# A graph network on one core: transposes and small products of two linear layers, by fours of node blocks

### What does this kernel compute?

```python
# layer 1
mean = agg / jnp.maximum(cnt, 1.0)[:, None]
return mean @ W_l.T + b_l + x @ W_r.T
...
# layer 2: m is the sum of the messages of each node
gi = m @ w_ih.T + b_ih
gh = features @ w_hh.T + b_hh
i_r, i_z, i_n = jnp.split(gi, 3, axis=-1)
h_r, h_z, h_n = jnp.split(gh, 3, axis=-1)
r = jax.nn.sigmoid(i_r + h_r)
z = jax.nn.sigmoid(i_z + h_z)
n = jnp.tanh(i_n + r * h_n)
h_new = (1.0 - z) * n + z * features
```

### What was edited?

Transposes take the 32 columns of four blocks at once, 128x128, seven per linear part in two banks, as t3's do. `catT` then holds four blocks in its four groups of 32 rows. The weights are stored four times, once per row group, laid out on the host, so there are 15 weight loads and not 18. Products go through the row groups in turn, each with a PSUM bank of its own (0 to 3), and one semaphore tells VectorE that all are done. VectorE reads the four banks in two instructions in layer 1 and in four in layer 2.

```diff
-        l1_w = sb("l1_w", [2 * D, D])
+        l1_w = sb("l1_w", [P, D])
-        gate_w = sb("gate_w", [2 * D, 4 * D])
+        gate_w = sb("gate_w", [P, 4 * D])
...
-            def transpose_out(step, n, base):
-                for g in range(XPOSE):
-                    c = 128 * len(four(g))
-                    evacuate(f"{step}_xpose{g}", catT[0:n, 512 * g:512 * g + c],
-                             bank(f"{step}_xpose{g}")[0:n, 0:c], catT_ready, base + g + 1)
+            def transpose_out(step, base):
+                for g in range(2):
+                    k, n = 4 * g, P * min(4, QUADS - 4 * g)
+                    evacuate(f"{step}_xpose{g}", catT[:, P * k:P * k + n], bank(f"{step}_xpose{g}")[:, 0:n], catT_ready, base + g + 1)
...
-                 (l1_w[0:D, :], a["W_rT"]), (l1_w[D:2 * D, :], a["W_lT"]),
+                 (l1_w[:], a["l1_w"]),
...
-                 (gate_w[0:D, 0:2 * D], a["w_hhT"][:, 0:2 * D]), (gate_w[0:D, 3 * D:4 * D], a["w_hhT"][:, 2 * D:3 * D]),
-                 (gate_w[D:2 * D, 0:3 * D], a["w_ihT"]),
+                 (gate_w[:], a["gate_w"]),
...
-            empty("l1_linear", lambda b: V.tensor_tensor(y[:].rearrange("p h d -> p (h d)"), b[:, 0:HI * D],
-                                                         agg[:].rearrange("p h d -> p (h d)"), ALU.add))
+            dve.wait_ge(linear_filled, 1)
+            whole = HI // ROW_GROUPS * ROW_GROUPS
+            sums = psum[:, 0:ROW_GROUPS, 0:QUADS * D].rearrange("p k (g d) -> p g k d", d=D)
+            V.tensor_tensor(y[:, 0:whole, :].rearrange("p (g k) d -> p g k d", k=ROW_GROUPS), sums[:, 0:QUADS - 1],
+                            agg[:, 0:whole, :].rearrange("p (g k) d -> p g k d", k=ROW_GROUPS), ALU.add)
+            link(V.tensor_tensor(y[:, whole:HI, :], sums[:, QUADS - 1, 0:HI - whole, :], agg[:, whole:HI, :], ALU.add))
...
-            for g in range(GATES):
-                n = min(8, HI - 8 * g)
-                empty(f"l2_gates{g}", lambda b: V.tensor_tensor(
-                    gates[:, 8 * g:8 * g + n, :], b[:, 0:n * 4 * D].rearrange("p (h c) -> p h c", h=n),
-                    gate_b[:].unsqueeze(1).to_broadcast([P, n, 4 * D]), ALU.add))
+            dve.wait_ge(linear_filled, 2)
+            for k in range(ROW_GROUPS):
+                n = len(range(k, HI, ROW_GROUPS))
+                link(V.tensor_tensor(gates[:, k:HI:ROW_GROUPS, :], psum[:, k, 0:n * 4 * D].rearrange("p (h c) -> p h c", h=n),
+                                     gate_b[:].unsqueeze(1).to_broadcast([P, n, 4 * D]), ALU.add))
...
-            def transpose(step, n):
-                for g in range(XPOSE):
+            def transpose(step):
+
+                for g in range(2):
                     b = start(f"{step}_xpose{g}")
+                    for k in range(min(4, QUADS - 4 * g)):
+                        blocks_of = cat[:, four(4 * g + k)[0]:four(4 * g + k)[-1] + 1, :].rearrange("p h c -> p (h c)")
+                        rows_of = GROUP_ROWS * len(four(4 * g + k))
+                        last = nc.tensor.transpose(b[0:rows_of, k * P:(k + 1) * P], blocks_of, ident[:])
+                    last.then_inc(filled, 1)
+
+            def linear(weights, c):
+
+                for g in range(QUADS):
                     for k, h in enumerate(four(g)):
-                        last = nc.tensor.transpose(b[0:n, k * P:(k + 1) * P], cat[:, h, 0:n], ident[:])
-                    last.then_inc(filled, 1)
+                        rows_of = slice(GROUP_ROWS * k, GROUP_ROWS * (k + 1))
+                        last = nc.tensor.matmul(psum[:, k, g * c:(g + 1) * c], catT[rows_of, g * P:(g + 1) * P], weights[rows_of, :],
+                                                start=True, stop=True)
+                last.then_inc(linear_filled, 1)
...
-            transpose("l1", 2 * D)
-            b = start("l1_linear")
-            pe.wait_ge(catT_ready, XPOSE)
-            for h in range(HI):
-                last = nc.tensor.matmul(b[:, h * D:(h + 1) * D], catT[0:2 * D, h * P:(h + 1) * P], l1_w[:], start=True, stop=True)
-            last.then_inc(filled, 1)
+            transpose("l1")
+            pe.wait_ge(catT_ready, 2)
+            linear(l1_w, D)
```

More of the change, by code:

```diff
@@ L33 @@
 EPS = 1e-5
+WEIGHTS = 15
 ROUND = float(3 << 22)
@@ L277, in gnn_kernel @@
         catT_ready = sem("catT_ready")
+        linear_filled = sem("linear_filled")
         var_ready = sem("var_ready")
@@ L357, in far_part @@
             return far_sums(layer)[:, :, 0:GROUPS * c].rearrange("p j (a c) -> p j a c", a=GROUPS)[:, :, :, lo:lo + D]
-        XPOSE = -(-HI // 4)
-        GATES = -(-HI // 8)
         order = ["bounds", "codes0_0", "codes0_1", "wrel", "score_w", "score_wide", "codes1_0", "codes1_1"]
-        order += [f"l1_xpose{g}" for g in range(XPOSE)] + ["l1_linear"]
-        order += [f"l2_xpose{g}" for g in range(XPOSE)] + [f"l2_gates{g}" for g in range(GATES)]
-        order += ["t3_xpose0", "t3_xpose1"]
+        order += [f"{step}_xpose{g}" for step in ("l1", "l2", "t3") for g in range(2)]
         fill_no = {n: k for k, n in enumerate(order)}
@@ L765, in _ @@
                  (emb_rows[:], a["L2_gnn_edge_emb"]),
-                 (gate_w[0:D, 0:2 * D], a["w_hhT"][:, 0:2 * D]), (gate_w[0:D, 3 * D:4 * D], a["w_hhT"][:, 2 * D:3 * D]),
-                 (gate_w[D:2 * D, 0:3 * D], a["w_ihT"]),
+                 (gate_w[:], a["gate_w"]),
                  (b_ih[:], a["L2_gnn_b_ih"].partition_broadcast(P)), (b_hh[:], a["L2_gnn_b_hh"].partition_broadcast(P)),
                  (ws[:], a["L3_gnn_Ws"]), (waT[:], a["WaT"]), (compT, a["w_compT"]), (bases, a["bases"])]
-            assert len(w) == 18
+            assert len(w) == WEIGHTS
             for dst, src in w:
@@ L805, in _ @@
             act.wait_ge(iota_done, 3)
-            transpose_out("l1", 2 * D, 0)
+            transpose_out("l1", 0)
             root(2)
@@ L809, in _ @@
             feed(2)
-            transpose_out("l2", 2 * D, XPOSE)
+            transpose_out("l2", 2)
             act.wait_ge(gate_in, 1)
@@ L816, in _ @@
             act.wait_ge(attr_scored, 3)
-            for g in range(2):
-                k, n = 4 * g, P * min(4, QUADS - 4 * g)
-                evacuate(f"t3_xpose{g}", catT[:, P * k:P * k + n], bank(f"t3_xpose{g}")[:, 0:n], catT_ready, 2 * XPOSE + g + 1)
+            transpose_out("t3", 4)
             for g in range(QUADS):
@@ L849, in _ @@
             V.memset(cat[:], 0.0)
-            V.memset(emb[:], 0.0)
-            link(V.memset(gate_w[:], 0.0))
+            link(V.memset(emb[:], 0.0))
             dve.sem_inc(cleared, 1)
@@ L900, in _ @@
             dve.sem_inc(far_ready, 1)
-            dve.wait_ge(loaded["weights"], 16 * 18)
+            dve.wait_ge(loaded["weights"], 16 * WEIGHTS)
             link(V.tensor_copy(wa_wide[:], waT[:].unsqueeze(2).to_broadcast([D, 3, P])))
@@ L1623, in _ @@
             b = start("wrel")
-            pe.wait_ge(loaded["weights"], 16 * 18)
+            pe.wait_ge(loaded["weights"], 16 * WEIGHTS)
             nc.tensor.matmul(b[0:RELS, 0:D * D], compT, setup_weights[:, 0:D * D],
@@ L1661, in _ @@
             pe.wait_ge(cat_ready, 4)
[L1662 to L1669, removed]
-            pe.wait_ge(cat_ready, 5)
[L1671 to L1678, removed]
+            transpose("l2")
+            pe.wait_ge(catT_ready, 4)
+            linear(gate_w, 4 * D)
+            pe.wait_ge(cat_ready, 5)
+            transpose("t3")
+            pe.wait_ge(catT_ready, 6)
             for g in range(QUADS):
@@ L1727 @@
     give("L0_gnn_self_loop_weight", _np.reshape(inputs["L0_gnn_self_loop_weight"], (1,)))
-    give("W_lT", _np.transpose(inputs["L1_gnn_W_l"]))
-    give("W_rT", _np.transpose(inputs["L1_gnn_W_r"]))
-    give("w_ihT", _np.transpose(inputs["L2_gnn_w_ih"]))
-    give("w_hhT", _np.transpose(inputs["L2_gnn_w_hh"]))
+    give("l1_w", _np.tile(_np.concatenate([_np.transpose(inputs["L1_gnn_W_r"]), _np.transpose(inputs["L1_gnn_W_l"])]), (ROW_GROUPS, 1)))
+    w_ih, w_hh = _np.transpose(inputs["L2_gnn_w_ih"]), _np.transpose(inputs["L2_gnn_w_hh"])
+    none = _np.zeros((D, D), w_hh.dtype)
+    own = _np.concatenate([w_hh[:, 0:2 * D], none, w_hh[:, 2 * D:3 * D]], 1)
+    give("gate_w", _np.tile(_np.concatenate([own, _np.concatenate([w_ih, none], 1)]), (ROW_GROUPS, 1)))
     give("L2_gnn_edge_embT", _np.transpose(_np.reshape(inputs["L2_gnn_edge_emb"], (TYPES, D, D)), (2, 0, 1)))
```

### What does the profiler show before the change?

The page is one execution under the profiler, slowest core; times in us unless marked ns, Lnnn a source line. Parts: engine busy times, 40 slices in busy tenths (PEclk is TensorE's granted clock), DMA queues, the critical chain, the costliest instruction groups (busy, mean ns, idle before and its releaser), DMA issues.

```text
span 1667.2 us, 76861 instructions
## 1 busy us (share of the span) xinstructions
PE 1511.0 (91%) x32038; PEld 1336.8 (80%) x32038; DVE 1294.3 (78%) x2307; ACT 479.1 (29%) x1315; POOL 904.5 (54%) x910
## 2 busy tenths in 40 slices
PE   3999999999888887999999999866899999999995
PEld 3899989998765556889999999742788888888884
DVE  8689989997799994556566566445799999999997
ACT  0122222222388883133333333233011111111111
POOL 1466766676000000577777777400777777777773
PEclk9999999999699997899999999855899999999997
DMA  4889989997100006678777777339566656565651
GB/s 143 306 305 316 323 281 316 320 322 272 29 0 0 0 0 76 168 221 236 220 229 229 222 234 225 84 139 398 154 193 177 200 173 202 174 196 180 195 182 41
DMA packets 206377, 320.20 MB, mean 192 GB/s; under 512 B 44673, under 2 KB 186241, under 8 KB 198145
## 3 DMA queue, kind: packets, MB, share of 16 engines
q1 hardware_dynamic: 176086, 311.87, 56.2%
q0 software_dynamic: 28768, 7.61, 5.0%
q10 hardware_dynamic: 1482, 0.15, 0.1%
HBM read 207.42 MB, written 112.12 MB: 192 GB/s over the span
## 4 chain that ended last, share of the span: by engine, by line
PE 55%; DVE 19%; DMA 14%; issue 8%; DVEq 1%; POOL 1%; ACT 1%; SPq 1%; ACTq 0%; POOLq 0%
PE psum L1432 37%; DVE room L975 7%; DMA rows<-rows,row_ring 5%; DMA wide_room<-edge_codes 5%; PE psum L1445 3%; PE psum L1400 3%; DVE msg L1118 2%; PE psum L1477 2%; PE psum L1463 2%; DMA rows<-attr 2%; DVE band_room L1112 1%; PE psum L1460 1%; PE psum L1605 1%; DMA rows<-in_x,row_ring 1%; POOL rows L586 1%
## 5 line engine op out<-in xcount | busy, mean ns | idle before, releaser
L586 POOL DMA_INDIRECT rows<-rows,row_ring x651 | 652.5, 1002 | 569.4 <-issue 292.3
L1432 PE MATMUL psum<-xparts,room 128*128 128x80 bf16 x22785 | 873.3, 204 | 14.9 <-issue 5.9
L1432 PEld LDWEIGHTS psum<-xparts,room 128*128 128x128 bf16 x22785 | 842.3, 101 | 41.4 <-issue 37.4
L586 POOL DMA_INDIRECT rows<-in_x,row_ring x248 | 244.2, 985 | 167.6 <-issue 92.3
L1051 DVE TENSOR_TENSOR masked<-psum,in_group 128x720 f32<-128x720 f32 (+2 forms) x186 | 155.8, 838 | 169.6 <-PE psum L1432 159.9
L975 DVE TENSOR_TENSOR room<-catT,src_codes 128x1792 bf16<-128x1792 f16 x124 | 161.9, 1345 | 8.5 <-issue 8.1
L725 ACT CAST room<-psum 128x1000 bf16<-128x1000 f32 x186 | 157.8, 888 | 36.1 <-PE psum L1555 36.1
L1030 DVE TENSOR_SCALAR room<-room,block_code 128x1152 bf16<-128x1152 f16 x310 | 161.1, 523 | 6.9 <-DMA room<-edge_codes 5.8
L1445 PE MATMUL psum<-wrel_parts,wide_room 90*128 90x256 bf16 x1302 | 154.2, 275 | 0.0
L1445 PEld LDWEIGHTS psum<-wrel_parts,wide_room 90*128 90x128 bf16 x1302 | 122.7, 98 | 25.8 <-issue 11.7
L1555 PE MATMUL psum<-room 128*128 128x200 bf16 x806 | 105.4, 256 | 37.5 <-ACT room L725 25.1
(11 more groups left out here) (192 smaller groups left out, 1340.3 us busy)
## 6 DMA issues: line engine op xcount, KB each, us to landing
pick_one_hots<-room SPq DMA_DIRECT2D x62, 1440.0 KB
room<-pick_one_hots SPq DMA_DIRECT2D x62, 1120.0 KB
room<-pick_one_hots SPq DMA_DIRECT2D x62, 800.0 KB
room<-pick_one_hots SPq DMA_DIRECT2D x31, 640.0 KB
rows<-attr SPq DMA_DIRECT2D x25, 765.0 KB, 8.3
room<-edge_codes SPq DMA_DIRECT2D x62, 288.0 KB
room<-pick_one_hots SPq DMA_DIRECT2D x31, 480.0 KB
wide_room<-edge_codes SPq DMA_DIRECT2D x62, 224.0 KB
```

What stands on the lines that cost most here:

```text
L586: nc.gpsimd.indirect_dma_start(rows[:, q, t, 0:width], None, table_of(layer), bass.IndirectOffsetOnAxis(row_ring[:, q, t:t + 1], 0)).then_ ...
L1432: last = nc.tensor.matmul(picked_rows(layer, q)[:, t, :], one_hots[:, q, j, t * P:(t + 1) * P], xparts[:, j, k, :], start=j == 0 and k == ...
```

### What were the times without the change?

| | us |
|---|---|
| median of 3 runs | 1669.32 (1663.42 to 1670.21) |
| the profiled execution | 1669.17, span 1667.2 |
| TensorE busy (matmul) | 1511.0 (91%) |
| VectorE busy | 1294.3 (78%) |
| GpSimd busy | 904.5 (54%) |
| ScalarE busy | 479.1 (29%) |
| TensorE's share of the chain that ended last | 55% |

### What was expected?

It took the two linear layers, which nothing overlaps, to sit in a chain to the end. Savings of 3.7 + 5.8 + 3.9 + 3.0 = 16.4 us, less 1 to 2 us, gave 1654 us, range 1647 to 1662.

### Faster or slower?

The kernel now needs 0.82% less time.

The changed kernel took 1653.74 us (median of four runs from 1650.46 to 1657.64) beside 1669.14 us before: a ratio of 0.9918, 95% interval 0.9899 to 0.9937. Measured again later beside another set of runs of the kernel before, it was 0.992 (0.9894 to 0.9947). So the kernel became faster, by about 13 to 15 us.

What follows compares the result with a forecast made beforehand.

Steps and rivals of the forecast that it cites:

- What bounds the stretch: Both linear layers: nothing overlaps them and everything behind is a chain, so time saved there moves the end.
- Transposes: Both linear layers: seven transposes with both copies take 2.44 us to first product, as t3's, saving 3.7 and 3.9 us.
- Products: Both linear layers: 50 records over four row groups take 3.3 to 4.5 us, say 3.8; layer 1 saves 5.8.
- Bank reads: Layer 2: four reads after all products take 2.8 us; with 3.8 for products against 9.56, 3.0 us saved.
- Given back: Start of layer 2: row store queues behind one-hot loads running until about 665; 1 to 2 us taken off.
- The rival: Linear layers: 32-row weights' row groups don't overlap, clock stays 0.5 longer into layer 2; about 1671 us, no own chance given.

### Why the prediction held

The prediction was 1654 us, 1647 to 1662; measured were 1653.74 and later 1654.34.

- **What bounds the stretch.** It said that nothing overlaps the two linear parts, so that time saved there moves the end. This holds for both. With layer 1's part put back as it was, the kernel took 1660.99 us, 7.3 more than the change and some 8 less than before. Of the 10.1 us of layer 1's part, though, only these 7 arrived at the end.

- **Transposes.** It priced seven transposes of 128 columns with their two copies by another table of the kernel before that already does them so, where it took 2.44 us to the first product. Measured: 2.41 and 2.35 us, where there were 6.11 and 6.31. One transpose of all 128 columns takes 1.73/7 = 0.25 us, one of 32 columns took 4.85/25 = 0.19 us in layer 1 and 5.39/25 = 0.22 in layer 2: the count falls by 3.6 and the price of one rises by little.

- **Products: the main cause of the gain.** It priced 50 records at 3.3 to 4.5 us from the weight loads of another product that goes round four row groups, 0.065 us each. They took 3.16 and 3.24 us, 0.063 to 0.065 each, where they had taken 9.60 and 8.89. That the turn of the row groups does this is shown: the same products in the same banks, one row group after the other, took 8.36 and 8.54 us, with each weight load 328 ns long in either order and with TensorE granted half its clock, 1.2 GHz, throughout both stretches. At that clock the records of one row group start 0.21 us apart, in the kernel before too. The prediction's 0.19 us for the old form was a mean over two clocks, 13 records 0.11 us apart at 2.4 GHz and 37 at 0.21, so at one clock the new form gains more than the two stretches say. The Trainium skill says in "TensorE: Matmul & The Clock Gate", section "Part 3: Packing small matmuls — row/col tiling", that a weight load runs beside matmuls in flight only where its row group is another. The times of the two orders agree, 8.36 against 3.16 us. The records by themselves do not show it: a matmul of 0.37 us that comes every 0.21 us overlaps the next in the trace in either order, and its end is modelled there.

- **Bank reads.** It feared 2.8 us for four reads that can no longer run beside the products. They took 2.40 us. Products and reads together took 5.76 us and not the 6.6 of the sum.

- **Given back.** It took 1 to 2 us off, because the store of layer 1's rows, which layer 2's gathers need, would queue behind the one-hot loads. That wait came, and the size was far too small. From its first picks to its linear part's transposes, layer 2 took 408.6 us before and 414.5 and 414.9 in two traces of the change: 5.8 and 6.3 us back. The first gather started 4.90 and 5.95 us after layer 2's first picks, and 1.43 us after them in the kernel before; by the eleventh batch layer 2 was 1.1 and 4.7 us later, counted from its first picks. With the store put ahead of the second batch's loads, the gather started 1.43 us after the picks and the loss by the eleventh batch was gone. With the store on another queue it started 3.71 us after them, and 1.2 us were lost by the eleventh batch. The rest of the 5.8 us in the first trace is mostly something that the prediction did not have: a pause of GpSimd that was 2.17 us before and 5.56 there, across which 3.5 us were lost. The last 1.2 and 1.6 us came little by little and are not explained.

- **Luck.** The linear parts saved 17.9 us and not 16.4, and layer 2 gave back about 6 and not 1 to 2. What is left is about 12 us, where 14.4 to 15.4 were forecast; the interval of the whole time's gain, 10.5 to 16.9 us, holds both. The first trace ended 14.7 us earlier than the kernel before, because layer 1's transposes began 1.4 us earlier and what follows layer 2's linear part took 1.1 us less; the second ended 10.4 us earlier, with the same 1.4 and 2.7 us more behind. No run shows either as a doing of the change: the first transposes of layer 1, before which nothing relevant was changed, came between 642.65 and 647.71 us in the six traces of the new kernels. So that the median fell within 1 us of the forecast is luck; the direction and the size of the gain in the linear parts are not.

- **The rival** had the row groups not overlap for 32-row weights and the clock stay low into layer 2, to 1671 us. The first half fell by the products' 3.16 us. Of the second, the granted clock was 0.50 over the whole of both linear parts, where its mean had been 0.61 in each, but it did not stay low longer into layer 2: it rose to 1.00 4.1 us after the first picks, and 4.2 us after them before. The first 390 records of the picks took 16.03 us, where they had taken 16.05.

What stays open: why the late gather cost 1.1 us by the eleventh batch in one trace of the change and 4.7 in the other, and whether products that go through the row groups in turn need a bank per group. Products of different row groups into one bank were not tried.

### What carries over to other kernels?

Small products whose time is their weight loads, as these, gain from taking row groups in turn, and the row to price them by is another product of the kernel that already does, at the same granted clock: its weight loads per us are the rate. Before counting such a saving in full, look at what the earlier end waits for: a small store that others need, behind loads that nobody needs yet, can become the next wait. Here its place in the order of transfers mended that, and another queue did not.

### What did the runs show of the hardware that was not expected?

GpSimd pauses in layer 2 between the 113th and the 114th of 279 gathers, in all seven traces, with nothing in the trace that it waits for, and the length varies. In the change's first trace the chain of waits has it:

```profile
823.14 5.56 issue
828.70 0.99 POOL rows L584
```

Across it the lead of layer 2's batches over the kernel before fell from 10.3 to 6.8 us. The kernel with the store ahead of the second loads had one of 3.83 us:

```profile
823.40 0.94 POOL L583 DMA_INDIRECT rows<-rows,row_ring  x1 [0.30 <-issue]
828.17 0.99 POOL L583 DMA_INDIRECT rows<-rows,row_ring  x1 [3.83 <-issue]
```

With layer 1's part as before it was 3.88 us, with one row group after the other 2.27, and 2.16 or 2.17 in the kernel before, the change's second trace and the kernel with the store on its own queue. The cause is open; that it comes at the same gather each time speaks for the program's own course and against chance events. This spread of 3.4 us is as large as the effects that were left to be told apart at the end, so those were read from stretches of the traces and not from the whole times.
